# Two attentions and a sorted expert layer on one core: the hand-ordered loop is written out, the small attention leads by one chain, and the routing moves into the last round

## The chip, the cores and the metric

The kernel runs on one core of a Trainium2 chip. Its time is the device time of one execution in microseconds; the median of three runs of the kernel before is 1071.46 us (1071.25 to 1072.4). TensorE is called PE below, VectorE DVE, ScalarE ACT, GpSimd POOL and SyncE SP.

## The reference

The input is x of (4, 512, 128). Layer 0 normalises it and adds to it two attentions and a mixture of experts; layer 1 adds a causal attention and a spiking feed-forward layer. Cut to what matters here:

```
xn = layernorm(x)
# A, the large attention: 16 heads of 64 on conv(xn), softmax within 8 chunks of 64 keys
w   = softmax(scores, axis=-1)              # in each chunk
out = (chunk_out * sum_w).sum(chunks) / (total + 1e-09)
# B, the small attention: 16 heads of 8 on ln1(xn)
x2  = xn + msa(ln1(xn))
# experts: each token goes to the expert with the largest gate logit
h   = ln2(x2);  e = argmax(h @ gate_w + gate_b)
y   = gelu(h @ w1[e]) @ w2[e]
# layer 1: x += causal_attention(xn, WQ, WK, WV) + spikes(relu(xn @ W_fc.T)**2 @ W_proj.T)
```

## The kernel before

Four heads of one batch make a chain: 16 chains of A and 16 of B. Scores are computed transposed, in tiles of 128 keys by 2x512 queries in fp32, and each tile passes through a ring of three PSUM slots of two banks. The steps of a chain have short names, which stand in a table `STEPS`:

- A: `qA`, `kA` project queries and keys; ACT copies the high part, DVE the low part (`QH`, `QL`, `KH`, `KL`). `PA` (8 tiles) are rough scores whose maxima DVE takes (`maxA`); `mA` turns them into a shift, copied by ACT (`MT`). `SA` (8 tiles) are the exact scores in four matmul pairs each; ACT writes their exponentials to `eA`. `L` (2) sums the chunks; `r`, `cw`, `TOT`, `ct`, `cf`, `cfh`, `cfl` make the factors. `BC` (8 tiles) spreads a factor, by which DVE multiplies `eA`. `VA` (4 groups of 16 matmuls) multiplies with the values, ACT copies the result (`oA`, twice), and `yA` projects it and DVE adds it to `acc1`.
- B: `PB` (8 tiles, DVE takes `maxB`), `mB` and `QBs` (the shifted queries), `SB` (8 tiles, ACT writes `eB`), `VB` (2 groups of 16), `oB` (ACT copies), then four small DMAs on SP's queue spread the sums into `rB`, ACT takes the reciprocal, `sB` scales, `yB` projects and adds to `acc2`.

All engines run the same table: each takes from it the steps that concern it, in that order, and waits on semaphores for the others. A round of the loop (`Fori(0, ITERS - 1)`, 15 times) holds the rest of chain i of A and B and, for the steps named in `NEXT`, the beginning of chain i+1. So `PB` of the next chain is in a round, but `SB`, `VB` and `yB` belong to the same chain as A's `SA`. The steps of `NEXT` alone are the prologue; those not in it are the epilogue. PE opens a tile only when the tile three places earlier in the ring has been read.

Behind the epilogue stand, one after the other: the second layer norm of `acc2` (`layer_norm(2, ...)`), its transposes (L785), the gate's matmuls (L1028), one-hot rows and ranks (L1033 to L1037), DVE's computation of each token's slot, 16 indirect DMAs that scatter the tokens by expert (L557), their reading back (`zg`), and transposes (L1066). Then a loop of six iterations runs four slots of 128 tokens each through the experts: POOL copies the slot's tokens (L566), PE computes the hidden layer (L1043), ACT applies gelu, PE transposes it (L1050), DVE copies that (L1341), and PE computes the output (L1057). The address of the expert's weights is loaded into PE's registers once per iteration. 16 indirect DMAs gather the output, and layer 1 follows.

Of the kernel before, what the change touches and what calls it, by code (L numbers as in the profile page):

```python
# [1434 lines left out]
```

## Time and profile before

| | |
|---|---|
| median of 3 runs | 1071.46 us |
| the profiled execution | 1077.26 us, its span 1075.5 us |
| mean granted clock of PE | 0.920 |
| busy in the span | PE 871.6 us (81%), DVE 685.1 (64%), ACT 465.6 (43%), POOL 196.5 (18%) |
| chain that ended last | PE 59%, DVE 13%, ACT 9%, issue 7%, DMA 5%, SP's queue 4%, POOL 3% |

The times of the rows below are microseconds from the first instruction of the profiled execution, unless a row gives a mean in ns. A duration of PE's is that of a merged group, and its end is modelled; the distance from one group's start to the next start on the same engine is the better measure of what it occupies.

### The profile page before, as it was taken

Reading aid. Unit: us, or ns where it says so; the run is one execution under the profiler, and the core shown is the slowest. Engines: PE = TensorE matmul, PEld = TensorE weight load, DVE = VectorE, ACT = ScalarE, POOL = GpSimd, SP = SyncE. Lnnn points to the kernel's source line nnn. Section 1 sums busy time; section 2 is a strip of 40 time slices with the busy share of each in tenths; the row PEclk is TensorE's granted clock in tenths of the full one; section 3 lists DMA queues with packets and bytes.
Section 4 is the critical chain, followed back from the end, with each engine's and each line's share of the span. In section 5 each row is a group of like instructions: output and inputs, shape, how many; then the busy total and the mean of one; then the engine's idle time right before and its main releaser. Section 6 shows DMA issues by size and latency. Waiting matters only on the chain.

```text
span 1075.5 us, 16258 instructions
## 1 busy us (share of the span) xinstructions
PE 871.6 (81%) x5686; PEld 427.7 (40%) x5687; DVE 685.1 (64%) x901; ACT 465.6 (43%) x622; POOL 196.5 (18%) x333
## 2 busy tenths in 40 slices
PE   2779999899998999999899998999985068807883
PEld 2434434244342434424244342433425045605552
DVE  5675776868668686776968769696644013323775
ACT  3327355463645537355463644627442022204451
POOL 5100220201102020220202202010100611050344
PEclk9789999999999999999999999999996579967996
DMA  7150000000000000000000000000004120010000
GB/s 203 66 183 1 18 17 0 17 0 17 8 9 17 0 17 0 17 17 0 17 0 17 14 3 17 0 17 0 17 4 156 39 64 25 20 49 1 10 10 20
DMA packets 29239, 29.79 MB, mean 28 GB/s; under 512 B 6404, under 2 KB 19207, under 8 KB 29223
## 3 DMA queue, kind: packets, MB, share of 16 engines
q1 hardware_dynamic: 19510, 18.62, 5.6%
q0 software_dynamic: 7696, 10.04, 3.6%
q10 hardware_dynamic: 2016, 0.93, 0.3%
q8 instruction: 8, 0.13, 0.1%
q14 instruction: 9, 0.07, 0.0%
HBM read 16.99 MB, written 11.53 MB: 27 GB/s over the span
## 4 chain that ended last, share of the span: by engine, by line
PE 59%; DVE 13%; ACT 9%; issue 7%; DMA 5%; SPq 4%; POOL 3%; DVEq 0%; ACTq 0%; POOLq 0%; PEldq 0%
PE ps L924 6%; PE ps L904 6%; DVE eA L1240 3%; PE ps L990 3%; DMA rB<-oB 3%; PE ps L936 3%; PE ps L883 3%; SPq L443 3%; PE ps L959 3%; PE ps L887 3%; PE ps L889 3%; PE ps L885 3%; DVE maxB L1231 3%; PE ps L1043 3%; PE ps L896 2%
## 5 line engine op out<-in xcount | busy, mean ns | idle before, releaser
L1235 DVE TENSOR_REDUCE maxA<-ps 128x16 bf16<-128x1024 f32 x128 | 153.4, 1219 | 27.1 <-PE ps L972 27.1
L1240 DVE TENSOR_TENSOR eA<-eA,ps 128x1024 f32<-128x1024 f32 x128 | 150.0, 1215 | 9.0 <-PE ps L947 9.0
L1231 DVE TENSOR_REDUCE maxB<-ps 128x2 bf16<-128x1024 f32 x128 | 149.0, 1221 | 0.2 <-PE ps L896 0.2
L673 ACT ACTIVATE eA<-ps 128x1024 f32<-128x1024 f32 x128 | 120.0, 1024 | 44.0 <-PE ps L889 44.0
L936 PE MATMUL ps<-eA,VA 128*32 128x512 f32 x1024 | 122.9, 598 | 11.1 <-ACT oA L695 11.1
L677 ACT ACTIVATE eB<-ps 128x1024 f32<-128x1024 f32 x128 | 123.8, 1023 | 1.3 <-PE ps L955 0.7
L1247 DVE TENSOR_TENSOR QBs<-QB,ps 128x512 fp32r<-128x512 f32 x16 | 11.0, 687 | 119.7 <-PE ps L862 119.7
L529 POOL TENSOR_TENSOR cr<-cr,cw 128x512 f32<-128x512 f32 x16 | 20.3, 1270 | 354.6 <-DVE cw L1244 354.6
L883 PE MATMUL ps<-QH,KH 64*128 64x512 f32 x256 | 74.3, 573 | 3.2 <-DVE maxB L1231 3.2
L924 PE MATMUL ps<-eB,VB 128*32 128x512 f32 x512 | 71.9, 687 | 0.1
L947 PE MATMUL ps<-cfl,spread 64*128 64x512 f32 x256 | 54.7, 466 | 15.0 <-ACT eB L677 7.7
L972 PE MATMUL ps<-KH,QH 64*128 64x512 f32 x256 | 52.4, 463 | 14.2 <-DVE maxA L1235 13.1
L904 PE MATMUL ps<-eA,cst 128*32 128x512 f32 x512 | 61.4, 598 | 0.0
L508 POOL DMA_DIRECT2D QB<-q_rows x64 | 32.5, 508 | 147.8 <-ACT eB L677 107.4
L896 PE MATMUL ps<-KB,QB 64*128 64x512 f32 x256 | 54.7, 465 | 4.7 <-DVE eA L1240 2.4
L936 PEld LDWEIGHTS ps<-eA,VA 128*32 128x32 f32 x1024 | 26.9, 109 | 70.7 <-issue 48.2
L955 PE MATMUL ps<-QBs,KB 64*128 64x512 f32 x256 | 50.7, 455 | 2.5 <-ACT eA L673 0.9
L695 ACT COPY oA<-ps 128x512 f32<-128x512 f32 x32 | 18.4, 576 | 78.6 <-PE ps L936 78.6
L1341 DVE COPY cw<-ps 128x512 f32<-128x512 f32 x12 | 8.3, 691 | 69.0 <-PE ps L1050 69.0
L887 PE MATMUL ps<-QH,KL 64*128 64x512 f32 x256 | 51.6, 394 | 0.0
L885 PE MATMUL ps<-QL,KH 64*128 64x512 f32 x256 | 51.3, 393 | 0.0
L972 PEld LDWEIGHTS ps<-KH,QH 64*128 64x128 f32 x256 | 21.6, 184 | 74.4 <-DVE maxA L1235 25.3
(215 smaller groups left out, 1374.3 us busy)
## 6 DMA issues: line engine op xcount, KB each, us to landing
q_rows<-stg SPq DMA_DIRECT2D x12, 256.0 KB, 2.3
k_rows<-stg SPq DMA_DIRECT2D x12, 256.0 KB, 2.3
QB<-q_rows POOLq DMA_DIRECT2D x64, 48.0 KB, 2.0
KB<-k_rows POOLq DMA_DIRECT2D x64, 48.0 KB, 2.1
eA<-in_L_ffn_w_dram SPq DMA_DIRECT2D x2, 1024.0 KB, 7.9
by_expert<-cw POOLq DMA_DIRECT2D x1, 1536.0 KB, 8.4
v_all<-by_expert SPq DMA_DIRECT2D x3, 512.0 KB, 5.4
expert_out<-eB SPq DMA_DIRECT2D x6, 256.0 KB, 2.3
```

What stands on the lines that cost most here:

```text
L673: s.activation(eA[:, 2 * pair:2 * pair + 2, 2 * h + j % 2, :], t, ACT.Exp, scale=SCALE_A).then_inc(s_eA, 1)
L677: s.activation(e, t, ACT.Exp, scale=SCALE_B).then_inc(s_eB, 1)
L883: t.matmul(dst, KH[rows, keys], QH[rows, pair, :], start=True, stop=False)
L885: t.matmul(dst, KH[rows, keys], QL[rows, pair, :], start=False, stop=False)
L887: t.matmul(dst, KL[rows, keys], QH[rows, pair, :], start=False, stop=False)
L896: mm = t.matmul(tile[:, i, :], QB[rows, j * P:(j + 1) * P], KB[rows, h, :], start=True, stop=True)
L904: mm = t.matmul(ps[32 * place:32 * place + 32, 6, :], cst[:, C_SELL + 32 * kt:C_SELL + 32 * kt + 32], eA[:, j, kt, :], start=(kt == 0), st ...
L924: mm = t.matmul(ps[32 * j:32 * j + 32, 7, :], VB[:, kt, j, :], eB[:, j, q, :], start=(kt == 0), stop=(kt == KT - 1))
L936: mm = t.matmul(ps[64 * q + 32 * z:64 * q + 32 * z + 32, 6, :], VA[:, kt, 32 * z:32 * z + 32], eA[:, 2 * p + q, kt, :], start=(kt == 0), s ...
L1231: v.tensor_reduce(top[:, h, :, 0:1], t, AX_X, ALU.max).then_inc(s_maxB, 1)
L1235: v.tensor_reduce(top[:, :, NCH * h:NCH * h + NCH], t.rearrange("p i (c k) -> p i c k", c=NCH), AX_X, ALU.max).then_inc(s_maxA, 1)
L1240: v.tensor_tensor(e, e, t, ALU.mult).then_inc(s_wts, 1)
```

## The change

The loop is gone. A function `sequence` writes the whole program out once into a list `ORDER` of (step, chain), from three tables `ROUND[2]`, `ROUND[1]` and `ROUND[0]`, where the key is how many chains of B are in the round, and `PLAN` says 2 in the first round, 1 in fourteen, 0 in the last. So from round 1 on B is one chain ahead of A, and the last round has A alone. All engines walk through `ORDER`; addresses and counts that were registers are constants.

With B's lead come a second buffer for `QB` and `KB`, loaded two chains ahead, and a reading of `wqT`, `wkT` and `v_all` in place, without POOL's copies to `wA` and `VA`. `EXTRA` places the second layer norm (`N2S`, `N2N`), its transposes (`ZT`), the gate (`GL`), the ranks (`RK`) and the scatter (`SC`) between and behind A's steps of the last round. The layer norm's standard deviation there is exp(0.5 ln(v)). The weights of the experts go to a tensor of their own (`big`) when `acc2` is complete.

The expert loop changes too: POOL copies the first weight of the slot's expert (128x512) to `w1s`, PE computes the hidden layer already transposed in four matmuls of 128 tokens, ACT's gelu writes it to `heT`, and the transposes and DVE's copies are gone.

```diff
+        ("PB", 0, 0, 0), ("sB", 1), ("L", 0), ("L", 1), ("cw",), ("PB", 1, 1, 0), ("yB", 1), ("r",),
+        ("PB", 3, 0, 0), ("TOT",), ("cf",), ("ct",)],
+    1: [
+        ("QBs", 0), ("qA",), ("mB", 0), ("kA",), ("L", 0), ("PA", 2, 0), ("SB", 1, 0, 0), ("SB", 2, 0, 0), ("L", 1),
+        ("PA", 0, 0), ("r",), ("SB", 3, 0, 0), ("cw",), ("PA", 1, 1), ("SB", 0, 0, 0), ("TOT",), ("PA", 2, 1),
+        ("ct",), ("cf",), ("PA", 1, 0), ("VB", 0, 0), ("cfh",), ("SB", 2, 1, 0), ("SB", 0, 1, 0), ("cfl",),
+        ("PA", 0, 1), ("SB", 3, 1, 0), ("BC", 0, 0), ("SB", 1, 1, 0), ("BC", 1, 0), ("oA", 0), ("BC", 1, 1),
+        ("BC", 3, 1), ("VB", 1, 0), ("BC", 0, 1), ("BC", 3, 0), ("VA", 0, 0), ("PA", 3, 0), ("oB", 0), ("BC", 2, 0),
+        ("VA", 0, 1), ("BC", 2, 1), ("PB", 3, 0, 0), ("rB", 0), ("PA", 3, 1), ("VA", 1, 0), ("oA", 1), ("VA", 1, 1),
+        ("PB", 1, 1, 0), ("PB", 1, 0, 0), ("PB", 2, 1, 0), ("mA",), ("yA",), ("SA", 0, 0), ("PB", 3, 1, 0),
+        ("SA", 2, 0), ("SA", 3, 1), ("PB", 0, 1, 0), ("SA", 1, 1), ("sB", 0), ("SA", 0, 1), ("PB", 0, 0, 0),
+        ("SA", 1, 0), ("SA", 2, 1), ("SA", 3, 0), ("PB", 2, 0, 0), ("yB", 0)],
...
+PLAN = (2, 1, 1, 1, 1, 1, 1, 1, 1, 1, 1, 1, 1, 1, 1, 0)
...
+EXTRA = {15: [(2, ("N2S",)), (6, ("N2N", 0)), (8, ("N2N", 1)), (10, ("N2N", 2)), (12, ("N2N", 3)), (14, ("ZT", 0)), (18, ("ZT", 1)), (20, ("ZT", 2)), (22, ("ZT", 3)), (30, ("GL",)), (36, ("RK",)), (38, ("SC", 0)), (40, ("SC", 1)), (41, ("SC", 2)), (42, ("SC", 3))]}
```

POOL's part of the loop, and of the expert loop:

```diff
+            def load_rows(c):
...
+                if c >= 2:
+                    pool.wait_ge(s_eB, 8 * c - 8)
...
+                    g.dma_start(QB[mine, c % 2, :], q_rows[rows, of_batch]).then_inc(s_qkB[c % 2], 16)
+                    g.dma_start(KB[mine, c % 2, j % 2, :], k_rows[rows, of_batch]).then_inc(s_qkB[c % 2], 16)
...
+            for key, c in ORDER:
+                kind = key[0]
+                if kind == "SB" and LAST_SB[c] == key and c + 2 < B_CHAINS:
+                    load_rows(c + 2)
+                elif kind == "oB" and c + 1 < B_CHAINS:
+                    copy_VB(c + 1)
+                elif kind == "cw":
+                    pool.wait_ge(s_sw, c + 1)
+                    g.tensor_tensor(cr[:], cr[:], cw[:], ALU.mult).then_inc(s_c1, 1)
...
             pool.wait_ge(s_sc, 16 * NT)
-            pool.wait_ge(s_zc, SLOT_TILES // 4)
-            with g.Fori(0, SLOT_TILES // 2) as i:
-                for u in range(2):
-                    pool.wait_ge(s_hf, i * 2 + (u + 1))
-                    g.tensor_copy(zs[:, u, :], zsT[:, bass.ds(i * 2 + u, 1), :].rearrange("p s t -> p (s t)")).then_inc(s_zs, 1)
...
+            with g.Fori(0, SLOT_TILES // 4) as i:
+                _, which = nc.values_load_multi_w_load_instructions(expert_of[0:1, bass.ds(i * 4, 4)], engines=(mybir.EngineType.Pool,),
+                                                                    min_val=0, max_val=EXPERTS - 1)
+                for u in range(4):
+                    pool.wait_ge(s_hf, i * 4 + (u + 1))
+                    g.tensor_copy(w1s[:, u % 2, :], w1e[:, bass.ds(which[u], 1), :].rearrange("p e f -> p (e f)")).then_inc(s_w1s, 1)
```

The hidden layer on PE, gelu and the deviation on ACT:

```diff
+            def hidden(i, u):
+
+                pe.wait_ge(s_w1s, i * 4 + (u + 1))
                 pe.wait_ge(s_hr, i * 4 + (u + 1))
-                t.matmul(ps[:, 2 + u % 2, :], zs[:, u % 2, :], w1e[:, bass.ds(which, 1), :].rearrange("p e f -> p (e f)"),
-                         start=True, stop=True).then_inc(s_hf, 1)
-
-            def hidden_transposed(i, u):
-                pe.wait_ge(s_hc, i * 4 + (u + 1))
-                pe.wait_ge(s_hr, i * 4 + (u + 3))
                 for f in range(FB):
-                    mm = t.transpose(ps[:, 4 + u % 2, f * P:(f + 1) * P], he[:, u % 2, f * P:(f + 1) * P], ident)
-                mm.then_inc(s_ht, 1)
+                    mm = t.matmul(ps[:, 2 + u % 2, f * P:(f + 1) * P],
+                                  w1s[:, u % 2, f * P:(f + 1) * P],
+                                  zsT[:, bass.ds(i * 4 + u, 1), :].rearrange("p s t -> p (s t)"), start=True, stop=True)
+                mm.then_inc(s_hf, 1)
...
-                hidden(i, 0, which[0])
-                hidden(i, 1, which[1])
-                hidden_transposed(i, 0)
-                for u in range(2, 4):
-                    hidden(i, u, which[u])
-                    hidden_transposed(i, u - 1)
-                    expert_output(i, u - 2, which[u - 2])
-                hidden_transposed(i, 3)
-                expert_output(i, 2, which[2])
+                hidden(i, 0)
+                for u in range(1, 4):
+                    hidden(i, u)
+                    expert_output(i, u - 1, which[u - 1])
...
-                    s.activation(he[:, u, :], ps[:, 2 + u, :], ACT.Gelu_apprx_tanh).then_inc(s_hr, 1)
+                    act.wait_ge(s_yf, i * 2 + (u + 1))
+                    s.activation(heT[u][:], ps[:, 2 + u, :], ACT.Gelu_apprx_tanh).then_inc(s_hr, 1)
...
+                elif kind == "N2S":
+                    act.wait_ge(s_var, 3)
+                    s.activation(small[:, STD:STD + NT], small[:, VAR:VAR + NT], ACT.Ln, bias=col(21)).then_inc(s_lnv, 1)
+                    act.wait_ge(s_lnv, 1)
+                    s.activation(small[:, STD:STD + NT], small[:, STD:STD + NT], ACT.Exp, scale=0.5).then_inc(s_std, 1)
```

How it moves instructions, at three places. ACT, from the last four exponentials of B (`eB`) to the first of A (`eA`) in a steady round. Before (`REGISTER_ALU` and `ISA` are sequencer instructions):

```order
L677 ACTIVATE eB<-ps 128x2x512
L692 COPY oB<-ps 128x512
L685 ISA
L659 ACTIVATE rB<-rB 128x512
L661 ACTIVATE rB<-rB 128x512
L694 ISA
L695 COPY oA<-ps 128x512
L694 REGISTER_ALU
L695 COPY oA<-ps 128x512
L701 REGISTER_ALU
L702 CAST MT<-ps 128x512
```

After; `big` is `oB` in the first of its rows and `rB` in the two behind it:

```order
L732 ACTIVATE eB<-ps 128x2x512 x4
L750 COPY oA<-ps 128x512
L747 COPY big<-ps 128x512
L714 ACTIVATE big<-big 128x512
L716 ACTIVATE big<-big 128x512
L750 COPY oA<-ps 128x512
L757 CAST MT<-ps 128x512
L728 ACTIVATE eA<-ps 128x2x512 x8
```

The first copy of `oA` stood behind `oB` and `rB` and now stands ahead of both; the second one stands behind `rB` as before.

PE in the middle of a round: `VB` is the row with `eB,VB`, later `eB,big`; `SB` reads `QBs,KB`, `BC` reads `cfl,spread`, `PA` reads `KH,QH`. Before:

```order
L924 MATMUL ps<-eB,VB 32x512 x8
L844 REGISTER_ALU
L955 MATMUL ps<-QBs,KB 128x512 x2
L844 REGISTER_ALU
L955 MATMUL ps<-QBs,KB 128x512 x2
L844 REGISTER_ALU
L972 MATMUL ps<-KH,QH 128x512 x2
L955 MATMUL ps<-QBs,KB 128x512 x2
L947 MATMUL ps<-cfl,spread 128x512 x2
L844 REGISTER_ALU
L955 MATMUL ps<-QBs,KB 128x512 x2
L947 MATMUL ps<-cfl,spread 128x512 x6
```

After:

```order
L962 MATMUL ps<-eB,big 32x512 x8
L994 MATMUL ps<-QBs,KB 128x512 x4
L1009 MATMUL ps<-KH,QH 128x512 x2
L994 MATMUL ps<-QBs,KB 128x512 x2
L986 MATMUL ps<-cfl,spread 128x512 x2
L994 MATMUL ps<-QBs,KB 128x512 x2
L986 MATMUL ps<-cfl,spread 128x512 x6
L962 MATMUL ps<-eB,big 32x512 x8
L986 MATMUL ps<-cfl,spread 128x512 x4
L975 MATMUL ps<-eA,v_all 32x512 x8
```

The pieces are alike; `VB` and `SB` are now one chain ahead of the others, and one `PA` has moved behind the second `SB`.

PE behind the last `BC` tiles of A's last chain. Before, where the transposes (`cst,eB`) and the gate (`gw,eB`) stand behind both output projections:

```order
L947 MATMUL ps<-cfl,spread 128x512 x2
L936 MATMUL ps<-eA,VA 32x512 x16
L990 MATMUL ps<-woT,oA 128x128 x8
L983 MATMUL ps<-wpP,oB 128x128 x4
L785 MATMUL ps<-cst,eB 128x128 x16
L1028 MATMUL ps<-gw,eB 128x8 x16
```

After, with the gate between two tiles of `BC` and the ranks (`hot_bf`) ahead of `yA`:

```order
L986 MATMUL ps<-cfl,spread 128x512 x4
L975 MATMUL ps<-eA,v_all 32x512 x8
L986 MATMUL ps<-cfl,spread 128x512 x6
L975 MATMUL ps<-eA,v_all 32x512 x8
L1039 MATMUL ps<-gw,eB 128x8 x16
L986 MATMUL ps<-cfl,spread 128x512 x2
L975 MATMUL ps<-eA,v_all 32x512 x16
L1043 MATMUL ps<-hot_bf,before_bf 128x128
L1045 MATMUL ps<-hot_bf,ones_bf 128x8x15
L1045 MATMUL ps<-hot_bf,ones_bf 128x8x14
```

The transposes of the layer norm have moved ahead of these rows, between the first `BC` tiles, and `yA` (`woT,oA`) stands behind the ranks.

## Rows read from the trace of the kernel before

**Rows 1.** Busy time in stretches: us, PE, PEld, DVE, ACT, POOL, clock, DMA share, GB/s.

```profile
128.12:173.36 45.24, 41.71 (x297) 17.96 (x296) 33.98 (x34) 23.30 (x29) 6.64 (x14) 1.00 0.04 10
173.36:219.92 46.56, 43.21 (x297) 18.28 (x296) 34.04 (x34) 23.30 (x29) 6.65 (x14) 0.96 0.04 10
...
811.60:864.90 53.30, 12.10 (x66) 10.93 (x66) 14.81 (x61) 4.70 (x6) 20.14 (x17) 0.52 0.32 100
873.40:943.70 70.30, 61.70 (x336) 43.17 (x336) 23.30 (x47) 15.61 (x25) 6.45 (x22) 0.92 0.06 19
```

**Rows 2.** Timeline of one round, PE and ACT: start, duration, engine, line.

```profile
186.53 0.99 PE L972 MATMUL ps<-KH,QH 64*128 64x512 f32 x6
187.45 1.92 PE L904 MATMUL ps<-eA,cst 128*32 128x512 f32 x16
189.31 0.74 PE L955 MATMUL ps<-QBs,KB 64*128 64x512 f32 x4
...
218.84 1.15 PE L983 MATMUL ps<-wpP,oB 128*128 x8
219.92 0.50 PE L883 MATMUL ps<-QH,KH 64*128 64x512 f32 x2
...
203.56 0.59 ACT L692 COPY oB<-ps 128x512 f32<-128x512 f32 x1 [4.08 <-PE ps L924]
208.15 0.63 ACT L659 ACTIVATE rB<-rB 128x512 f32<-128x512 f32 x1 [4.01 <-DMA rB<-oB]
...
209.36 0.56 ACT L695 COPY oA<-ps 128x512 f32<-128x512 f32 x1
...
221.16 7.48 ACT L673 ACTIVATE eA<-ps 128x1024 f32<-128x1024 f32 x8 [2.47 <-PE ps L889]
```

**Rows 3.** Timeline ahead of the loop, GpSimd, VectorE and PE.

```profile
6.19 0.62 POOL L482 CAST QB<-cst 128x512 fp32r<-128x512 f32 x1
...
70.01 9.15 DVE L1231 TENSOR_REDUCE maxB<-ps 128x2 bf16<-128x1024 f32 x8 [0.15 <-PE ps L896]
...
79.83 0.79 PE L883 MATMUL ps<-QH,KH 64*128 64x512 f32 x2 [3.21 <-DVE maxB L1231]
```

**Rows 4.** Timeline from the last round to the sorted tokens.

```profile
811.67 3.19 DVE L1156 BATCH_NORM_STATS2 stat<-acc 128x6 f32<-128x128 f32 x16
...
835.13 0.17 DVE L1328 CAST slot<-oB 128x16 int32<-128x16 f32 x1
...
770.23 0.50 PE L883 MATMUL ps<-QH,KH 64*128 64x512 f32 x2
...
817.59 4.19 PE L785 MATMUL ps<-cst,eB 128*128 128x128 f32 x16 [6.68 <-DVE eB L1175]
821.57 6.83 PE L1028 MATMUL ps<-gw,eB 128*128 128x8 f32 x32
...
864.89 4.51 PE L1066 MATMUL ps<-cst,v_all 128*128 128x128 f32 x24 [32.59 <-DMA v_all<-by_expert]
...
839.29 1.10 POOL L557 DMA_INDIRECT by_expert<-eB,slot  x1 [52.51 <-issue]
...
858.52 0.97 POOL L557 DMA_INDIRECT by_expert<-eB,slot  x1 [0.30 <-issue]
```

**Rows 5.** Timeline of PE in one iteration of the expert loop.

```profile
897.96 1.98 PE L1043 MATMUL ps<-eA,cr 128*128 x4 [1.64 <-issue]
...
903.75 1.06 PE L1057 MATMUL ps<-eA,ct 128*128 x8
904.64 0.60 PE L1050 MATMUL ps<-cst,oA 128*128 128x128 f32 x4
...
908.97 3.58 PE L1043 MATMUL ps<-eA,cr 128*128 x4 [1.60 <-issue]
```

**Rows 6.** Groups of the expert loop: count | busy us, mean ns | idle before.

```profile
L740 ACT ACTIVATE oA<-ps 128x512 f32<-128x512 f32 x24 | 14.3, 597 | 55.5 <-PE ps L1043 55.5
...
L566 POOL COPY cr<-eB 128x128 f32 x24 | 7.0, 293 | 65.5 <-PE ps L1043 58.5 <-PEq L1070 7.0
```

More of the change, by code:

```diff
@@ new lines, with before @@
+AFTER = {"PA": [("qA",), ("kA",)], "mA": [("PA", j, h) for j, h in JH], "SA": [("mA",)], "r": [("L", 1)], "cw": [("r",)],
+         "TOT": [("cw",)], "ct": [("TOT",)], "cf": [("ct",)], "cfh": [("cf",)], "cfl": [("cfh",)], "BC": [("cfl",)],
+         "yA": [("oA", 0), ("oA", 1)], "mB": [("PB", j, h) for j, h in JH], "QBs": [("mB",)], "SB": [("QBs",)],
+         "oB": [("VB", 1)], "rB": [("oB",)], "sB": [("rB",)], "yB": [("sB",)]}
+def before(key):
+    if key[0] == "L":
+        return [("SA", j, key[1]) for j in range(HG)]
+    if key[0] == "VB":
+        return [("SB", j, key[1]) for j in range(HG)]
+    if key[0] == "VA":
+        return [("BC", 2 * key[1] + n, key[2]) for n in range(2)]
+    if key[0] == "oA":
+        return [("VA", key[1], 1)]
+    return AFTER.get(key[0], [])
@@ new lines, in sequence, with target, name, run @@
+def sequence():
+    done, seq = Counter(), []
+    starts = [sum(PLAN[:r]) for r in range(len(PLAN) + 1)]
+    def target(use, r, early):
+        small = use[0] in SMALL
+        if r + early >= len(PLAN):
+            return -1
+        if not small:
+            return r + early
+        return starts[r + early] + use[-1] if use[-1] < PLAN[r + early] else -1
+    def name(use):
+        return use[:-1] if use[0] in SMALL else use
+    def run(key, chain, rest):
+        while done[key] <= chain:
+            c = done[key]
+            for k in before(key):
+                if done[k] <= c and rest.get(k, -1) < c:
+                    run(k, c, rest)
+            if done[key] == c:
+                seq.append((key, c))
+                done[key] += 1
+    rounds = [(ROUND[PLAN[0]], AHEAD[PLAN[0]], -1)] + [(ROUND[n], AHEAD[n], r) for r, n in enumerate(PLAN)]
+    for uses, ahead, r in rounds:
+        marks = []
+        for i, use in enumerate(uses):
+            early = 1 if use in ahead else 0
+            marks.append((name(use), -1 if r + early < 0 else target(use, r, early)))
+        for i, (key, chain) in enumerate(marks):
+            seq += [(u, 0) for place, u in EXTRA.get(r, ()) if place == i]
+            rest = {}
+            for k, c in marks[i + 1:]:
+                rest[k] = max(rest.get(k, -1), c)
+            run(key, chain, rest)
+    return seq
@@ L160, in build, with all_of @@
+BANK_BEFORE = {}
+for _uses in BANK_USES.values():
+    _mine = [u for u in ORDER if u[0] in _uses]
+    BANK_BEFORE.update(zip(_mine[1:], _mine))
+LAST_SB = {_chain: _key for _key, _chain in ORDER if _key[0] == "SB"}
+assert all(c == COUNT[k, c] // 8 - (COUNT[k, c] % 8 == 0) for k, c in COUNT)
+def all_of(kind, pick, chain):
+    return max(COUNT[k, c] for k, c in COUNT if k[0] == kind and c == chain and pick(k))
 def build(nc, x, w_q, w_k, w_v, w_o, w_kgen, b_kgen, w_conv, b_conv, ln1_w, ln1_b, w_qkv, w_proj,
@@ L840, in open_tile @@
-            def open_tile(ring, use, it):
-                last = ring.before(use)
-                if last is not None:
-                    pe.wait_ge(*consumed(last[0], it - last[1]))
-                elif ring.section == "prologue":
-                    pe.wait_ge(s_vc, 4)
-                r = ring.slot(use)
-                return ps[:, 2 * r:2 * r + 2, :]
-            def open_bank(ring, use, it):
-                last = ring.before_in_bank(use)
-                if last is not None:
-                    pe.wait_ge(*read(last[0], it - last[1]))
```

915 lines of the change are left out of this document (411 added, 504 removed), and 42 rows, old and new, of tables (AHEAD, ROUND, STEPS).

## The prediction, on record before the result

> **What bounds the kernel now.** I read the chain that ended last first: PE holds 59% of it (the table above), so I then took the busy time in stretches. In a round of the loop PE is busy 41.71 of 45.24 us and 43.21 of 46.56, against DVE's 34.0 and ACT's 23.3 [rows 1]: PE is the bound there, and a round has 3.5 us in which it is idle. The two rounds differ by 1.3 us and in the clock, 1.00 against 0.96; they alternate so to the end. The last thirteen rounds, from the start of `SA` at 173.36 to that at 770.23, take 596.87 us, 45.9 each [rows 1, 4].
>
> The other stretches are of another kind. From 811.60 to 864.90 PE is busy 12.10 of 53.30 us at a granted clock of 0.52, about the lower level of 1.2 GHz [rows 1]: layer norm, gate, ranks, slots and scatter are a chain of dependences. In the expert loop PE is busy 61.70 of 70.30 us [rows 1], with 1.6 us of waiting for the sequencer at each turn [rows 5]. Ahead of the loop PE waits for DVE's last eight maxima of B (9.15 us) before the first `SA` at 79.83 [rows 3].
>
> The sum below is made against the profiled execution, 1077.26 us, which lies 5.8 us above the median of 1071.46. I take the same 5.8 off at the end.
>
> **Prologue and rounds 0 and 1.** The first `SA` no longer stands behind the eight `PB` whose maxima end at 79.16, but takes their place, one us behind 70.01 for `mA` and `MT`: about 71.0, so −8.8. The dip in the clock behind that wait goes too; I price it as a round's dip: the mean of 45.9 is 0.7 above the undipped 45.2 of [rows 1], so a dip in every second round is 1.4. Against that, `PLAN` puts a whole second chain of B ahead of round 2. Its price from the rows: a tile of two matmuls takes (187.45 − 186.53) / 3 = 0.31 us, a group of 16 takes 189.31 − 187.45 = 1.86, `yB` takes 219.92 − 218.84 = 1.08 [rows 2]. Eight `PB` and eight `SB` are 5.0, two `VB` 3.7, `yB` 1.1: +9.8. The two rounds' own stalls (next part) give −0.9. Sum −1.3: round 2's `SA` at 172.1.
>
> **A steady round.** PE's work is the same: 16 groups, the same tiles, `yA` and `yB`. Without stalls it comes to 40.2 us by the pitches above; 45.2 is measured, so 5.0 are stalls and the refilling behind them. Writing out the loop gives nothing in itself, because the turn costs nothing now: `yB` starts at 218.84 and `SA` of the next round at 219.92, just its own 1.08 [rows 2]. The Trainium skill, "Runtime: NRT & Kernel Launch", section "Instruction fetch mechanics", says that a taken branch to a page that isn't in the window must wait for a fetch, and would give the written-out loop something per turn. By the rule each of 15 turns would lose a stall that goes; by the row it is zero, and I take the row.
>
> I walked the new order of one round, step by step, with the durations of [rows 2]: `SB` of the ring's first slot waits for `PA` to be read, 0.8; `TOT` waits for `cw` 0.3; the `PA` behind it 0.45; the first `BC` waits for `cfl` and the ring 0.65; the other `SB` and `BC` tiles together 1.0, since DVE needs 9.15 / 8 = 1.14 us for a tile [rows 3] and ACT 7.48 / 8 = 0.94 [rows 2], where PE needs 0.31; `yA` 1.25. The last is the place that the order moves on ACT. The first `oA` now stands ahead of `oB`, and the second behind `rB`: 0.59 for each of two copies, 4.0 of DMAs, and 208.15 to 209.36, 1.2, for `rB` [rows 2], together with hand-overs 7.1 us from the end of the second `VA` group. PE has 5.9 us of work there (two groups of `VA`, four `PB`, tiles of `PA` and `BC`). What is gained ahead of it is that `VA` no longer waits for the first `oA`, which now is copied at once. The sum is 4.45, with 0.15 for hand-overs 4.6, so 44.8 us for a round. The dips: before, they cost 0.7 in the mean of a round; I keep it. That is 45.5 against 45.9, −0.4 a round, −5.2 for thirteen. Bounds: if ACT's 7.1 us were hidden and the ring never waited, the round would be 43 (−38 for thirteen); if each round has a dip and one more stall of 0.5, 46.7 (+10).
>
> With the prologue's −1.3, the `SA` of the last round starts at 763.7 in place of 770.23.
>
> **The last round, to the sorted tokens.** Before, it is 864.89 − 770.23 = 94.66 us [rows 4]: 41.4 to the layer norm at 811.67, then 23.5 to the slots at 835.13, then 29.8 (sixteen scatters 1.28 apart, from 839.29 to 858.52, the reading back and the transposes). The last 29.8 are not touched: only GpSimd, a queue and DVE work there. The 23.5 move. `acc2` is complete when `yB` of the lead has run, about 8.6 us behind the start of `SA`, because the last round has no B. From there I add: statistics 3.19 [rows 4], to 13.4 with the variance; four pieces of the norm up to 19.4 between DVE's own steps; transposes between the first `BC` tiles, at +20 to +24. Before, they took 821.57 − 817.59 = 3.98 and the gate 6.83, both at the lower clock; at the full one half of it. The gate stands behind seven of the eight `BC` tiles and two of the four `VA` groups, at about +37, and the last `BC` tile waits for DVE, which waits for the gate. Ranks come at +43 with the full clock, at +51 with the lower one; the slots 4 us behind that, so +47 to +55; plus 29.8, 76.8 to 84.8. Which clock PE gets depends on how it stands idle among those pieces, which no row shows; I take 80, −14.7. GpSimd has nothing of its own left in this round but `cr`, so `SC` is late only by the slots. `yA` and its copies move behind the ranks, and lie under the 29.8 us: nothing, and if that cover were gone, about 2.
>
> **The expert loop.** A turn is 908.97 − 897.96 = 11.0 us [rows 5]. A slot's transposes go (0.89 for the output, 904.64 − 903.75, is the pitch of four 128-wide matmuls in fp32 [rows 5]). The hidden layer in four such matmuls costs 0.89 like the output, so a slot is 1.78, four are 7.1; with 0.25 of issue at the address load and the 1.64 of the turn, 9.0. Six turns: 54, plus 3 for a first turn at the lower clock and dips (before, 70.3 against 66.1): 57 against 70.3, −13.3. The copy of the weight, 128x512 on GpSimd, isn't in the trace with this source; between the 0.293 of a 128x128 [rows 6] and 0.62 of a cast of 128x512 [rows 3] it is nearest to the second. It is released by the hidden layer two slots before, and PE has an output and a hidden layer to do meanwhile: 0.62 and gelu's 0.60 [rows 6] hide behind about 2.7 us. It would show from 2.7 on.
>
> **Sum.** −1.3 − 5.2 − 14.7 − 13.3 = −34.5; 1077.26 − 34.5 = 1042.8 for a profiled execution, 1037.0 for the median.
>
> **The rivals.** *The round's stalls don't appear* (0.12). For it: the ring's waits are short, and B's lead gives ACT and DVE work that is ready. Against: PE's idle 3.5 us came in places that all depend on a reader's 0.94 to 1.2 us per tile, and the new order has as many. Rounds of 43.4: −27 more, 1010.
>
> *The rounds gain nothing or lose* (0.12): `yA`'s 1.25 us wait becomes longer, its idle brings a dip to every round, 46.7 each, and the last round runs at the lower clock. Against the forecast that is 13 × 1.2 = 15.6 more, and 85 in place of 80 is 5 more: 1058.
>
> *Slower than before* (0.04). One mechanism: the list of instructions, sixteen rounds long, has to be fetched while the engines run. The clean turn of the loop says nothing of that, and [rows 1] have a DMA share of 0.04 in a round, room enough. If each round lost more than 34.5 / 13 = 2.7 us to it, the kernel would be slower; at 4 us per round it is 1037 + 4 × 13 = 1089. The section of the Trainium skill named above says that fetching in sequence is mostly hidden; no row of this trace has a stretch that tests it with PE so dense, apart from the prologue.
>
> *The change doesn't do what it says* in the expert loop is inside the range: if the weight's copy bounds it, a slot is as before, +13.
>
> **How the numbers follow.** The forecast's case has 0.70 and holds 1022 to 1052: two us for the prologue, 0.8 a round (10), 4 for the last round and 3 for the experts, not all of one sign. The two rivals at 1010 and 1058 have 0.12 each, the slower case 0.04, 0.02 are left for what I don't see. The range from 1012 to 1058 leaves out most of the slower case and half of each rival. A change of under 0.2%, about 2 us, can't be told from none here: faster 0.95, same 0.01, slower 0.04.
>
> **What would show it.** First `SA` near 71 and the third near 172; `SA` to `SA` 44.8 or 46.3 with PE idle 3 to 4 us, of which the largest wait is `yA`'s for the second `oA`, 1.2 us, with ACT's `rB` ahead of it still waiting 4 us for DMA; 80 us from the last `SA` to the transposes of the sorted tokens, with the slots about 50 us behind `SA`; a turn of the expert loop 9.0 us, with GpSimd's copy about 0.62 us. The prediction is wrong if PE waits for instructions in the rounds, if `cw` to `cfl` becomes the longest wait, or if GpSimd's copy takes 2.7 us or more.

## The result, and the profile after

The changed kernel takes 1058.59 us (median of four, 1055.69 to 1059.72) against 1071.47 us (1071.25 to 1072.4) for the kernel before: a ratio of 0.9874 with a 95% interval of 0.9853 to 0.9895. It is 1.3% faster, and 21.6 us slower than forecast. The profiled execution took 1055.69 us (span 1053.9). Its span is 21.6 us shorter than that of before, and it divides at three starts that both traces have: the first scores (`SA`) of chain 2, those of chain 15, and the transposes of the sorted tokens.

| stretch | before | after | measured | forecast |
|---|---|---|---|---|
| start to chain 2's `SA` | 173.36 | 189.78 | +16.4 | −1.3 |
| thirteen rounds to chain 15's `SA` | 596.87 | 587.78 | −9.1 | −5.2 |
| from there to the sorted tokens' transposes | 94.66 | 76.50 | −18.2 | −14.7 |
| from there to the end | 210.6 | 199.8 | −10.8 | −13.3 |

Three of the four parts came out near the forecast, two of them better. The start is off by 17.7 us. Busy time in stretches of the changed kernel, as in [rows 1] (us, PE, PEld, DVE, ACT, POOL, clock, DMA share, GB/s):

```profile
69.95:117.26 47.31, 41.18 (x264) 17.33 (x266) 35.05 (x33) 22.82 (x28) 5.55 (x10) 0.93 0.04 10
117.26:189.78 72.52, 64.03 (x407) 28.04 (x403) 47.51 (x46) 33.60 (x41) 9.81 (x19) 0.88 0.06 14
189.78:234.50 44.72, 41.11 (x297) 17.73 (x296) 34.43 (x33) 23.92 (x29) 5.56 (x10) 1.00 0.05 11
413.60:460.00 46.40, 42.75 (x299) 17.95 (x298) 34.55 (x33) 23.91 (x29) 5.55 (x10) 0.96 0.05 11
863.10:925.30 62.20, 52.39 (x384) 49.85 (x384) 7.01 (x24) 15.62 (x25) 13.57 (x22) 0.90 0.08 22
```

The first two rows are the time from chain 0's `SA` to chain 2's: 119.8 us. They hold 14.6 us in which PE is idle, and a granted clock of 0.93 and 0.88. The third row is an ordinary round, 44.7 us, with no lower clock in it; the fourth is one with a dip, 46.4. Of the thirteen rounds three are of the second kind (one more takes 45.5 us at the full clock); before there were six, nearly every second one, of which [rows 1] show one. The fifth row is the expert loop. The clock over the whole execution, 40 slices, is this line of the page:

```profile
PEclk9898898999999999999999999999997659958995
```

The end of a steady round (PE is idle 3.6 of its 44.7 us): ACT's timeline first, then PE's (start, duration, line), to set beside [rows 2]:

```profile
225.60 0.59 ACT L750 COPY oA<-ps 128x512 f32<-128x512 f32 x1 [7.61 <-PE ps L975]
226.08 0.59 ACT L747 COPY big<-ps 128x512 f32<-128x512 f32 x1
230.68 0.63 ACT L714 ACTIVATE big<-big 128x512 f32<-128x512 f32 x1 [4.01 <-DMA big<-big]
231.34 0.63 ACT L716 ACTIVATE big<-big 128x512 f32<-128x512 f32 x1
231.88 0.57 ACT L750 COPY oA<-ps 128x512 f32<-128x512 f32 x1
...
229.93 0.98 PE L934 MATMUL ps<-KB,QB 64*128 64x512 f32 x6
...
232.59 2.02 PE L1027 MATMUL ps<-woT,oA 128*128 128x128 f32 x16 [1.36 <-ACT oA L750]
234.54 0.50 PE L921 MATMUL ps<-QH,KH 64*128 64x512 f32 x2
```

ACT copies the first `oA`, then `oB` (its buffer is called `big` here); then it stands 4.01 us for the four small DMAs, does the two halves of `rB`, and only then the second `oA` at 231.88. PE has nothing left behind `PB` and `mA`, and `yA` waits 1.36 us for that copy. The list of waits adds this up; PE's two largest waits from 200 to 740 us (total us, times, longest) are

```profile
PE ps L1027 <- ACT oA L750: 17.2, 12, 2.1
PE ps L994 <- DVE maxA L1250: 10.3, 12, 0.9
```

1.4 us a round, where 1.25 was forecast.

The last round, PE, DVE and GpSimd in turn, to set beside [rows 4]:

```profile
777.56 0.79 PE L921 MATMUL ps<-QH,KH 64*128 64x512 f32 x2
...
788.12 3.19 DVE L1166 BATCH_NORM_STATS2 stat<-acc 128x6 f32<-128x128 f32 x16
...
826.24 0.17 DVE L1331 CAST slot<-route 128x16 int32<-128x16 f32 x1
...
796.94 2.08 PE L948 MATMUL ps<-cw,cst 128*128 128x512 f32 x2 [5.82 <-DVE cw L1259]
...
854.06 4.91 PE L1080 MATMUL ps<-cst,eB 128*128 128x128 f32 x24 [28.51 <-DMA eB<-by_expert]
...
828.35 1.10 POOL L610 DMA_INDIRECT by_expert<-eB,slot  x1 [30.09 <-issue]
...
847.60 0.97 POOL L610 DMA_INDIRECT by_expert<-eB,slot  x1 [0.30 <-issue]
```

`acc2` is complete, and the statistics start, 10.6 us behind `SA`; the slots stand at 48.7 (47 to 55 were forecast) and the transposes at 76.5. `TOT` waited 5.8 us for `cw`, which stands on DVE behind three pieces of the norm. From slots to transposes it is 27.8 us, 2 less than before. The expert loop, to set beside [rows 5] and [rows 6]:

```profile
885.86 2.05 PE L1062 MATMUL ps<-v_all,oA 128*128 x16 [1.57 <-issue]
...
895.32 3.28 PE L1062 MATMUL ps<-v_all,oA 128*128 x16 [1.59 <-issue]
...
L624 POOL COPY oA<-big 128x512 f32 x24 | 14.7, 616 | 50.7 <-PE ps L1062 43.5 <-PEq L1084 7.2
```

A turn is 9.46 us (895.32 − 885.86) in place of 11.0, with the same 1.6 us of waiting for the sequencer at its head, and GpSimd's copy of a 128x512 weight takes 0.616 us, hidden.

### The profile page after: what moved, and what is told of

Same layout as the page of the kernel before. It is cut to its first block, busy times and chain, and to the rows that moved or that the text cites. A ratio compares the mean times of both kernels' runs of the same rounds, so it can differ in the third digit from the quotient of the medians.

```text
span 1053.9 us, 14589 instructions
## 1 busy us (share of the span) xinstructions
PE 852.4 (81%) x5734; PEld 427.8 (41%) x5735; DVE 678.1 (64%) x877; ACT 473.3 (45%) x623; POOL 188.3 (18%) x270
## 4 chain that ended last, share of the span: by engine, by line
PE 60%; DVE 15%; ACT 8%; DMA 5%; issue 4%; POOL 3%; SPq 3%; ACTq 0%; DVEq 0%; POOLq 0%; PEldq 0%
PE ps L962 6%; PE ps L975 6%; PE ps L942 5%; PE ps L921 4%; PE ps L986 3%; PE ps L1027 3%; PE ps L1009 3%; ACT eB L732 3%; PE ps L927 3%; PE ps L925 3%; PE ps L923 3%; DMA big<-big 3%; SPq L513 3%; PE ps L997 3%; PE ps L1062 3%
## 5 line engine op out<-in xcount | busy, mean ns | idle before, releaser
L1246 DVE TENSOR_REDUCE maxB<-ps 128x2 bf16<-128x1024 f32 x128 | 153.7, 1227 | 80.0 <-PE ps L934 80.0
L728 ACT ACTIVATE eA<-ps 128x1024 f32<-128x1024 f32 x128 | 128.6, 1026 | 60.6 <-PE ps L927 50.1
L975 PE MATMUL ps<-eA,v_all 128*32 128x512 f32 x1024 | 123.6, 611 | 0.0
L962 PE MATMUL ps<-eB,big 128*32 128x512 f32 x512 | 69.2, 663 | 0.1
L1009 PE MATMUL ps<-KH,QH 64*128 64x512 f32 x256 | 58.4, 470 | 8.1 <-DVE maxA L1250 4.6
L1345 DVE TENSOR_SCALAR v_all<-ps 128x128 f32 x24 | 7.0, 292 | 89.1 <-PE ps L1071 89.1
L921 PE MATMUL ps<-QH,KH 64*128 64x512 f32 x256 | 63.0, 487 | 1.2 <-issue 0.7
L934 PE MATMUL ps<-KB,QB 64*128 64x512 f32 x256 | 59.4, 499 | 1.1 <-DVE maxB L1246 0.6
L975 PEld LDWEIGHTS ps<-eA,v_all 128*32 128x32 f32 x1024 | 28.5, 110 | 66.4 <-issue 54.9
L927 PE MATMUL ps<-MT,selA 64*128 64x512 bf16 x256 | 50.7, 391 | 0.0
```

Source lines behind the costliest of these rows:

```text
L728: s.activation(eA[:, 2 * pair:2 * pair + 2, 2 * h + j % 2, :], t, ACT.Exp, scale=SCALE_A).then_inc(s_eA, 1)
L921: t.matmul(dst, KH[rows, keys], QH[rows, pair, :], start=True, stop=False)
L962: mm = t.matmul(ps[32 * j:32 * j + 32, 7, :], VB[:, kt, j, :], eB[:, j, q, :], start=(kt == 0), stop=(kt == KT - 1))
L975: mm = t.matmul(ps[64 * q + 32 * z:64 * q + 32 * z + 32, 6, :], v_all[:, b * QT + kt, g_idx, 32 * z:32 * z + 32], eA[:, 2 * p + q, kt, :], ...
L1009: mm = t.matmul(tile[:, i, :], QH[rows, h, j * P:(j + 1) * P], KH[rows, :], start=True, stop=True)
L1246: v.tensor_reduce(top[:, h, :, 0:1], t, AX_X, ALU.max).then_inc(s_maxB, 1)
```

## The experiments

Every kernel is compared with the kernel before on its own chip; that one's median was 1070.7 to 1073.3 us. A difference between medians taken on two chips holds the difference of the chips too; where it is small, the difference of the two ratios is given beside it.

**The loop alone.** In the kernel before, on each engine:

```diff
-            with pe.Fori(0, ITERS - 1) as it:
+            for it in range(ITERS - 1):
```

> The kernel before, its loop of 15 rounds written out on every engine, order and instructions otherwise the same. Theory: the turn of the loop costs nothing and fetching a longer program costs nothing: 1071 us within 2. Rival 1, the turns cost something that the timeline doesn't show: 15 turns of 0.3 us or more, 1066 or less. Rival 2, fetching costs: 1 us per round or more, 1085 or more.

Measured: 1061.47 us (1059.26 to 1063.57), ratio 0.9905 (0.9872 to 0.9938). Of the 12.9 us that the change brings, 10 come from writing out the loop, with the old order. My theory fell, and the first rival's number held. The clean rounds (those at the full clock) are 44.8 us in place of 45.2, and three of the thirteen from chain 2 on have a dip (a clock of 0.96 over the round) in place of six. Where a round got shorter shows at its end, ACT's second copy of `oA` and then PE from the last `VA` group, before and here:

```profile
214.91 0.59 ACT L695 COPY oA<-ps 128x512 f32<-128x512 f32 x1 [4.98 <-PE ps L936]
...
212.91 1.92 PE L936 MATMUL ps<-eA,VA 128*32 128x512 f32 x16
...
215.80 2.05 PE L990 MATMUL ps<-woT,oA 128*128 x16 [0.30 <-ACT oA L695]
```

```profile
213.75 0.59 ACT L695 COPY oA<-ps 128x512 f32<-128x512 f32 x1 [4.99 <-PE ps L936]
...
211.76 1.92 PE L936 MATMUL ps<-eA,VA 128*32 128x512 f32 x16
...
214.48 2.02 PE L990 MATMUL ps<-woT,oA 128*128 128x128 f32 x16
...
217.41 1.16 PE L983 MATMUL ps<-wpP,oB 128*128 128x128 f32 x8
218.49 0.50 PE L883 MATMUL ps<-QH,KH 64*128 64x512 f32 x2
```

2.89 us lie between the two starts before, 2.72 here, and no wait for `oA` is listed any more. At the turn itself nothing changed on PE: 218.49 − 217.41 is 1.08 us, as in [rows 2]. So the turn does cost PE nothing, as that row said; what I had left out is the address and count arithmetic in registers that every engine does inside a round, and that constants replace. Most of it is hidden: up to the first `VA` group, 29.2 us behind `SA`, a clean round is the same in both kernels within 0.05 us. What is lost comes behind it, in each clean round: 0.17 us from ACT's second copy of `oA` to `yA` (0.89 above and 0.90 in most rounds before, 0.73 here), 0.11 from `yA` to `yB` (3.04, 2.93), and about 0.1 in the four small DMAs ahead of `rB`. That the arithmetic is the cause, there and for the rarer dips, is inferred: the two kernels differ in nothing but the loop and its registers.

**Without the lead.** In the changed kernel:

```diff
-PLAN = (2, 1, 1, 1, 1, 1, 1, 1, 1, 1, 1, 1, 1, 1, 1, 0)
+PLAN = (1, 1, 1, 1, 1, 1, 1, 1, 1, 1, 1, 1, 1, 1, 1, 1)
```

and `EXTRA`'s steps stand behind the last round.

> The changed kernel without the lead: one chain of B in each of the 16 rounds, and layer norm, gate, ranks and scatter behind the last round; new buffers, written-out order and expert loop stay. Theory: the lead's loss at the start (16.4 us up to round 2) and the last round's gain (18.2) both go: round 2's first scores near 173, 95 us from the last chain's first scores to the sorted tokens' transposes, 1057 to 1061 in all. Rival, the loss at the start has nothing to do with the second chain: it stays, and only the last round's gain goes, 1075.

Measured: 1051.37 us (1047.22 to 1053.56), ratio 0.9825 (0.9793 to 0.9856): under both ranges, and faster than the changed kernel by 7.2 us in the medians, 5.3 by the ratios, whose intervals just touch. Chain 2's `SA` stands at 160.97, 28.8 us ahead of the changed kernel's and even ahead of the 173 that I had expected. The last round to the sorted tokens takes 99.0 us, 22.5 more. Its first two rounds:

```profile
71.68:116.24 44.56, 40.30 (x289) 16.80 (x290) 34.26 (x32) 23.62 (x29) 5.55 (x10) 1.00 0.05 11
116.24:160.97 44.73, 41.12 (x297) 17.72 (x296) 34.44 (x33) 23.93 (x29) 5.53 (x10) 1.00 0.05 11
```

Both are ordinary rounds from the first one on, with the full clock and 7.9 us of idle PE. So the late start belongs to the round with two chains. Its price is 28.8 us, and at the end the lead gives 22.5 back.

**The lead without routing in the last round.**

```diff
+    seq += [(u, 0) for place, u in EXTRA.get(len(PLAN) - 1, ()) if place >= 1000]
```

with all places in `EXTRA` set to 1000.

> The changed kernel with its lead, but layer norm, gate, ranks and scatter behind the last round. Theory, the last round's 76.5 us become the round of A alone (about 38) and the chain of before behind it (about 53): 88 to 92, so 1070 to 1075 us; the lead without the routing in the last round is a loss against the kernel without a lead (1051.4). Rival, the routing's pieces delay A in the last round about as much as they save: 76 to 80, 1058 to 1062 us.

Measured: 1065.89 us (1062.81 to 1072.13), ratio 0.9926 (0.9897 to 0.9955). From chain 15's `SA` (778.63) to the transposes it is 90.5 us, in the range of the theory, so the pieces in the last round save 14.0 us of that stretch. The median is under the theory's 1070 and only 7.3 us above the changed kernel's (5.6 by the ratios): the profiled execution here was the slowest of its kernel, that of the changed kernel its fastest. How much of the 14 us reaches the median stays open.

**Another order for the two-chain round.** A new table `ROUND[2]`: the steps of `ROUND[1]` without `L`, `r`, `cw`, `TOT`, `ct` and `cf`, in which `PB` is the second chain's, then this block, which holds them:

```
("mB",1), PB, ("QBs",1), PB, SB, PB, SB, ("L",0), SB, PB, SB, ("L",1), ("r",), PB, ("VB",0,1), SB, PB, ("cw",),
SB, SB, PB, ("TOT",), SB, PB, ("VB",1,1), ("oB",1), ("ct",), ("cf",), ("rB",1), ("sB",1), ("yB",1)
```

> The changed kernel with another table for the round that has two chains of B: the steps of the ordinary round, then the second chain's scores and the next chain's rough scores interleaved tile by tile with the sums of A. Theory, waits in the order of that table and the lower clock behind them make the start late: round 2 begins at 178 to 184 in place of 189.8, and the kernel takes 1048 to 1054 us. Rival, a second chain costs that much wherever its steps stand: 188 to 192, 1057 to 1062 us.

Measured: 1067.53 us (1061.33 to 1073.85), ratio 0.9955 (0.9927 to 0.9984). Chain 2's `SA` stands at 202.4, later than in either case that I had allowed. Its first two rounds:

```profile
71.55:125.45 53.90, 45.11 (x296) 19.80 (x296) 36.96 (x34) 23.20 (x29) 5.53 (x10) 0.94 0.04 9
125.45:202.40 76.95, 60.56 (x374) 25.50 (x373) 46.35 (x44) 33.44 (x40) 9.78 (x19) 0.86 0.05 13
```

25.2 us of idle PE, and a clock of 0.94 and 0.86. The order matters much, but mine was worse: it leaves the second chain's small DMAs, reciprocal and `yB` with nothing beside them, which is PE's longest wait there:

```profile
163.63 2.05 PE L1022 MATMUL ps<-big 128*128 128x128 f32 x8 [7.17 <-DVE big L1282]
```

It shows that the price isn't fixed. It does not show that a cheap order exists.

**The reciprocal behind the second `oA`.** In `ROUND[1]`:

```diff
-        ("VA", 0, 1), ("BC", 2, 1), ("PB", 3, 0, 0), ("rB", 0), ("PA", 3, 1), ("VA", 1, 0), ("oA", 1), ("VA", 1, 1),
-        ("PB", 1, 1, 0), ("PB", 1, 0, 0), ("PB", 2, 1, 0), ("mA",), ("yA",), ("SA", 0, 0), ("PB", 3, 1, 0),
+        ("VA", 0, 1), ("BC", 2, 1), ("PB", 3, 0, 0), ("PA", 3, 1), ("VA", 1, 0), ("oA", 1), ("VA", 1, 1),
+        ("PB", 1, 1, 0), ("PB", 1, 0, 0), ("PB", 2, 1, 0), ("rB", 0), ("mA",), ("yA",), ("SA", 0, 0), ("PB", 3, 1, 0),
```

> The changed kernel, with the reciprocal of B's sums behind the second copy of A's output in the ordinary round (it stood between the two copies). Theory, this copy's wait for the reciprocal and so for four small DMAs holds the output projection 1.4 us in each round: the wait goes, a round is 43.4 to 43.8 in place of 44.75, 1040 to 1046 us. Rival, DVE's or ACT's tiles behind it take over the wait: rounds 44.5 or more, 1055 to 1060.

Measured: 1035.84 us (1034.91 to 1037.2), ratio 0.9677 (0.9649 to 0.9705), 22.7 us below the changed kernel's median (21.1 by the ratios), and under the theory's 1040. The end of a round, ACT and then PE:

```profile
223.19 0.59 ACT L750 COPY oA<-ps 128x512 f32<-128x512 f32 x1 [3.39 <-PE ps L975]
223.80 0.63 ACT L714 ACTIVATE big<-big 128x512 f32<-128x512 f32 x1
...
223.05 0.97 PE L934 MATMUL ps<-KB,QB 64*128 64x512 f32 x6
...
224.18 2.00 PE L1027 MATMUL ps<-woT,oA 128*128 128x128 f32 x16
226.12 0.50 PE L921 MATMUL ps<-QH,KH 64*128 64x512 f32 x2
```

`oA` is copied at 223.19 as soon as its group ends, `rB` behind it doesn't wait any more, and `yA` follows `mA` at once. The theory's 43.4 to 43.8 us is nearly what a clean round now takes, 43.2. But most rounds aren't clean. The first two rounds, then two ordinary ones:

```profile
70.46:117.09 46.63, 40.37 (x264) 17.19 (x266) 35.03 (x33) 22.83 (x28) 5.54 (x10) 0.96 0.05 11
117.09:181.54 64.45, 56.52 (x408) 24.97 (x404) 46.47 (x46) 33.70 (x41) 9.80 (x19) 1.00 0.07 15
270.60:315.00 44.40, 42.31 (x297) 17.95 (x296) 34.32 (x34) 24.02 (x29) 5.54 (x10) 0.96 0.05 11
315.00:358.20 43.20, 40.94 (x297) 17.68 (x296) 34.25 (x34) 24.01 (x29) 5.54 (x10) 1.00 0.05 12
```

Eleven of the thirteen rounds are like the third row, 44.4 or more with a clock of 0.96 or less; two are like the last, 43.2. So 1.55 us a round were gained and 0.8 went to more dips. The first two rows matter for the start: they have the changed kernel's two-chain table and nearly its idle time (14.2 us), but a clock of 0.96 and 1.00, and take 111.1 us in place of 119.8. Of these 8.7 us 8.3 are busy time of PE (96.9 us in place of 105.2 for the same steps), which is the clock's; PE's idle time differs by 0.4 only, since other waits grew by most of the 1.4 that `yA` no longer waits.

**Both.** No lead, and the reciprocal moved.

> Both edits of the runs before together: no lead, routing behind the last round, and the reciprocal of B's sums behind the second copy of A's output. Theory, the two are independent, 1051.4 less what the reciprocal's place gave the lead's kernel in thirteen rounds (0.72 each) and in the first two (1 to 8): 1034 to 1041 us. Rival, without the lead the four small DMAs are late for the scaling and the projection of B, and rounds stay at 44.8 or more: 1049 to 1054.

Measured: 1033.26 us (1030.14 to 1037.5), ratio 0.9659 (0.963 to 0.9688): the fastest median of the study, just under the theory's 1034. It is 25.3 us below the changed kernel, where the two edits gave 7.2 and 22.7 apart; by the ratios 23.0 against 5.3 and 21.1. The 3 to 5 us that are missing to the sum are no more than the spread of four ratios, so that the two are independent is neither refuted nor shown. With the reciprocal moved the lead costs 2.6 us of the median, which isn't clear of the spread either. In the profiled execution rounds are 44.2 in the mean.

**Routing drawn forward.** Two tables of their own for the last round without a lead, and one with it, all with the reciprocal moved. The first puts B's scores ahead of A's tiles but the second `VB` behind `cfl` and a tile, the second puts all of B's scores and both `VB` ahead of A's last factors (`ct` to `cfl`), the third keeps the lead and puts gate and ranks among the first three tiles:

```
first:  ... ("cf",), ("SB",1,1,0), ("cfh",), ("cfl",), ("BC",0,0), ("VB",1,0), ("oB",0), ("BC",1,0), ...
second: ... ("SB",1,1,0), ("VB",1,0), ("oB",0), ("ct",), ("cf",), ("cfh",), ("cfl",), ("BC",0,0), ...
third:  ... ("cfl",), ("BC",0,0), ("BC",1,0), ("GL",), ("VA",0,0), ("BC",0,1), ("RK",), ("BC",1,1), ("SC",0), ...
```

> As the run before, with a table of its own for the last round: all of B's steps first, then layer norm, gate, ranks and scatter as soon as acc2 is complete, and A's last weighted tiles and output behind the scatter's issue. Theory, routing can be drawn into the last round without a lead: acc2 is complete about 27 us behind the last chain's first scores, slots 22 to 25 us later, so 79 to 83 us to the sorted tokens in place of 99, 16 to 20 us less than the run before, 1015 to 1024 us. Rival, B's own chain (four small DMAs, reciprocal, projection) and a lower clock hold it up: 90 us or more, 1026 or more.

Measured: 1038.45 us (1036.37 to 1040.19), ratio 0.9695 (0.9672 to 0.9718), as the rival had it. 98.4 us from chain 15's `SA` to the sorted tokens, not 79 to 83: PE waited 5.1 us for `cfl` ahead of the first `BC`, with B's second `VB` queued behind it.

> No lead, the reciprocal moved, and a second table for the last round: the second half of B's scores and values stand ahead of A's factors, which had held them 5 us before. Theory, acc2 is complete about 35 us behind the last first scores in place of 47, slots at 58 to 60 in place of 71, 87 to 90 us to the sorted tokens in place of 98.4: 1025 to 1029 us, under the 1033.3 with routing behind. Rival, PE at the lower clock in the pieces between costs what the order gains: 94 or more, 1033 or more.

Measured: 1033.71 us (1031.82 to 1037.23), ratio 0.9626 (0.9591 to 0.9662): the median is that of the run without either table (1033.26), the ratio lower by 0.0033 with overlapping intervals. PE, then DVE, with chain 15's `SA` at 738.39:

```profile
763.74 1.92 PE L969 MATMUL ps<-eB,big 128*32 128x512 f32 x16 [2.49 <-ACT eB L739]
769.88 1.22 PE L993 MATMUL ps<-cfl,spread 64*128 64x512 f32 x4 [4.21 <-DVE cfl L1284]
...
779.08 1.48 PE L1027 MATMUL ps<-big 128*128 128x128 f32 x8 [2.01 <-DVE big L1287]
...
781.32 3.19 DVE L1173 BATCH_NORM_STATS2 stat<-acc 128x6 f32<-128x128 f32 x16
...
805.66 0.18 DVE L1338 CAST slot<-route 128x16 int32<-128x16 f32 x1
```

Statistics at +42.9 us (35 expected), slots at +67.3 (59), transposes at +95.1. `VB` came in time, but `yB` did not: oB, four DMAs, `rB`, `sB` take 15.3 us from `VB`'s start to `yB`'s, and in that time PE is busy 7.0 us and its clock 0.78. The rival's numbers held (94 or more, 1033 or more); of its cause, the lower clock is there, but B's serial chain is what the steps behind wait for.

> The changed kernel with its lead, the reciprocal behind the second copy, and in the last round layer norm, gate and ranks ahead of nearly all weighted tiles of A. Theory, in the changed kernel the slots wait for A's tiles on DVE and PE (48.7 us behind the first scores); here they come at 33 to 37, and 63 to 67 us pass to the sorted tokens in place of 75.6: 1024 to 1028 against 1035.8. Rival, the norm itself or the lower clock of the gate's matmuls sets the time: 72 us or more, 1033 or more.

Measured: 1035.38 us (1025.86 to 1036.47), ratio 0.9636 (0.9588 to 0.9685), not to be told from the kernel with the reciprocal moved alone (1035.84, 0.9677 with an interval that overlaps). DVE and PE, with chain 15's `SA` at 766.74:

```profile
776.25 3.19 DVE L1173 BATCH_NORM_STATS2 stat<-acc 128x6 f32<-128x128 f32 x16
...
807.47 0.17 DVE L1338 CAST slot<-route 128x16 int32<-128x16 f32 x1
...
835.24 4.60 PE L1087 MATMUL ps<-cst,eB 128*128 128x128 f32 x24 [7.09 <-DMA eB<-by_expert]
```

Slots at +40.7 (33 to 37 expected) and transposes at +68.5 (63 to 67), 7.1 us earlier than there; most of the expected gain at that place. It doesn't reach the median, though one of the four executions, at 1025.86, is in the range expected. The profiled execution was the slowest of the four. In it the start had the lower clock again; its instructions are up to the last round those of the kernel with the reciprocal moved alone, whose rows stand above:

```profile
71.66:118.10 46.44, 40.45 (x264) 17.04 (x266) 34.98 (x33) 22.83 (x28) 5.55 (x10) 0.96 0.04 11
118.10:189.23 71.13, 63.84 (x406) 28.06 (x402) 46.61 (x46) 33.70 (x41) 9.79 (x19) 0.88 0.06 14
```

117.6 us against 111.1, with PE idle 13.3 us against 14.2 and busy 104.3 against 96.9: the 6.5 us are the clock's.

**The old expert loop** put back into the changed kernel: the expert loop's part of the diff under "The change" is undone, with nothing else.

> The changed kernel with the expert loop of before (copy of the tokens, one hidden matmul, transposes, DVE's copies). Theory, the new loop saves 1.6 us of an iteration of 11.0, six times, and the same again where the clock is lower: 10 to 13 us more than the changed kernel, 1068 to 1072 us. Rival, the gain of 10.8 us behind the sorted tokens is from elsewhere (weights loaded earlier, a clock that happened to be better): 1057 to 1062 us.

Measured: 1060.29 us (1058.13 to 1065.81), ratio 0.9908 (0.9876 to 0.9939): 1.7 us above the changed kernel (3.6 by the ratios), which the spread of the runs doesn't tell from nothing, and far from 10. By the median the rival held. A turn is the old 11.0 us. The first five turns take 56.6 us from its first hidden layer at 863.23, against 52.6 in the changed kernel and 59.2 before. The old loop ran all turns but the first at the full clock here; before, one more of them was 1.6 us longer and the first 0.9, and in the changed kernel three of the first five are 1.4 us or more over 9.46. Over all profiled executions here the first five turns of the old loop take 56.6 to 60.1 us (four executions, two kernels besides this one) and those of the new one 50.0 to 52.6 (ten). So the new loop does save time, 4 to 10 us in five turns; this pair shows the least of it.

**The two kernels once more,** for a second profile.

> The kernel before once more, for a second profile. Theory, its first profile (span 1075.5) had the lower clock in every second round and in three of six turns of the expert loop by chance, and the usual run has fewer: span 1067 to 1071. Rival, profiling itself costs the 5.8 us: span 1075 again.

> The changed kernel once more, for a second profile. Theory, the late start is the order's: round 2 again at 188 to 191 where the lower clock falls into the first two rounds, about 181 where it does not; rounds of 44.75 or 46.4. Rival, the start was a chance of the one profile: round 2 at 176 or earlier.

Measured: spans 1067.8 and 1058.1. For before, round 2 is at 174.8 and the rounds are 45.88 in the mean, again with six dips; 7.1 of the 7.7 us that it is shorter than its first profile lie behind the sorted tokens, 203.5 us in place of 210.6. The theory's span held, but not its reason: the dips came again, the long end did not. For the changed kernel, round 2 is at 188.4, the rounds 45.5 with five dips in place of three, the last one 76.3, the end 202.0. Of six profiled executions with the change's two-chain table, five have chain 2's `SA` at 188.4 to 190.9 and one at 181.5.

## Why the prediction was wrong

**What bounds the kernel** held: PE in the rounds, dependences behind them.

**Prologue and rounds 0 and 1** is the step that failed: −1.3 forecast, +16.4 measured. Three of its four terms held together: without the lead chain 2's `SA` stands at 160.97, 12.4 us ahead of before, where −8.8, −1.4 and −0.9 make −11.1; the first `SA` came at 69.95 for the 71.0 forecast. What failed is the fourth, the price of the second chain, which I took as PE's work alone, 9.8 us, "from the rows" of a steady round, as if all its waits were hidden. It is 28.8 us against the kernel without a lead. It isn't the clock's luck alone either: in the one execution that kept the full clock in the second part, chain 2's `SA` stands at 181.5, against 161.5 without the lead and with the reciprocal moved too, and 20 us are still twice the forecast.

From chain 0's `SA` to chain 2's it is 119.8 − 89.3 = 30.5 us. The runs divide that so: PE's idle time, 14.6 against 7.9, 6.7 us; the lower clock, 8.3 us of busy time against the execution with the reciprocal moved (7.4 between two executions of that same order); and 15.5 of busy time that are left. Of these the chain's own work at the full clock is 9.8 by my pitches, and four further `PB` and one `mB` that now stand ahead of chain 2 too are about 1.6. The remaining 4 us I can't assign; one dip of 1.2 to 1.7 us may be in it, since the execution compared with had a clock of 0.96 in its first part. The waits are many small ones (the longest 1.9 us, `yB` for `sB`). I read them so, and no run shows it by itself: a round with two chains has two of B's serial ends, `oB` to `yB`, and both must be covered by the same A. My walk went through one steady round and no other.

**A steady round.** The total was near, 45.2 against 45.5, but for a wrong reason. "Writing out the loop gives nothing in itself" failed: it gave nearly all of the round's gain, since the old order written out has rounds of 45.2 in the mean too, and clean ones of 44.8. The new order of the steps gave nothing; that the walk through it came to 44.8 as well is luck. In the walk, `yA`'s 1.25 us was right (1.4), and the experiment that takes it away shows that it is worth 1.55 us in a clean round, half of which more dips took back. The rule of the Trainium skill that I set against the row ("Runtime: NRT & Kernel Launch", section "Instruction fetch mechanics"), a fetch stall where a taken branch leaves the fetched pages, would have had the sign of the gain right. But no row shows such a stall on PE: from `yB` to the next `SA` it is 1.08 us with the loop and without it.

**The last round** held nearly: statistics at +10.6 for `acc2` at 8.6, slots and transposes at the places forecast, 76.5 for 80. The part that I had called untouched gave 2 us of that. The walk had no term for `TOT`'s wait for `cw`, 5.8 us, PE's longest wait from chain 0's `SA` to the slots; I had named this as a sign of being wrong. It stayed inside the slots' range.

**The expert loop** was over-priced. It takes 62.2 us, where 57 was forecast: a turn is 9.46 us, not 9.0, and more turns had a dip than I allowed for. I also took before's 70.3 as its usual time. With the old loop in the changed kernel the first five turns are 4.0 us longer, with the sixth 5.6, and the medians 1.7 us apart.

**The reference to the median.** I took 5.8 us off, the distance of before's profiled execution. The second profile, 7.1 us shorter at the end and below the median, shows that these were an accident of that one execution; the changed kernel's profiled execution was its fastest, 2.9 below its median. That is 8.7 of the 21.6 us. The four stretches make up the other 12.9.

Of the rivals none is what happened. "The rounds gain nothing or lose" gives the measured number, 1058, but by luck: the rounds did gain, 9.1 us, and the last round was short.

## What to carry to other kernels

Price a new first round by walking that round, not by adding work at the steady round's pitch: the second chain cost 28.8 us where its work is 9.8, in waits, in a lower clock that came in five of six executions, and in part unexplained. Where an engine's queue has a copy behind a step that waits for a DMA, move the copy ahead; one place in one table was worth more (about 2%) than the whole change (1.3%). Compare several profiled executions before an offset or a stretch of one of them is taken as the kernel's.
